# Folding cross attention's key weights into its query weights, and moving the last attention's Q and K projections to the masked-score phase of the next step

**Trace summary.** How to read it: one execution, slowest core, us unless ns; L and a number is a source line. 1 busy time by engine, 2 the same in 40 slices (tenths; PEclk the granted TensorE clock), 3 DMA queues, 4 the chain that set the end, 5 groups by cost and what they waited for, 6 DMA issues and landing times.

```text
span 729.3 us, 17950 instructions
## 1 busy us (share of the span) xinstructions
PE 665.3 (91%) x6176; PEld 492.2 (67%) x6192; DVE 486.3 (67%) x1802; ACT 349.8 (48%) x753; POOL 252.8 (35%) x444
## 2 busy tenths in 40 slices
PE   4788999999999999999999999999999999979764
PEld 3456677777767777677767777767777776657443
DVE  3656486867767686767767686668777686754442
ACT  2134546364634546373644646463654646354321
POOL 3132434352433434343333425243343425224010
PEclk9689999999999999999999999999999999999775
DMA  8935243251606143251605234151605233100000
GB/s 245 252 117 152 66 130 89 88 145 45 188 17 179 51 119 97 80 152 44 187 16 164 67 100 116 66 165 38 193 17 168 65 102 103 44 2 15 2 15 14
DMA packets 46893, 71.38 MB, mean 98 GB/s; under 512 B 3760, under 2 KB 39280, under 8 KB 43760
## 3 DMA queue, kind: packets, MB, share of 16 engines
q1 hardware_dynamic: 46832, 70.67, 32.6%
HBM read 41.30 MB, written 29.36 MB: 97 GB/s over the span
## 4 chain that ended last, share of the span: by engine, by line
PE 77%; DVE 13%; issue 6%; ACT 2%; DMA 1%; POOL 1%; DVEq 0%; SPq 0%; ACTq 0%; POOLq 0%
PE misc L812 10%; PE acc L812 8%; PE misc L818 7%; PE acc L1012 6%; DVE rsum L707 4%; PE misc L1088 4%; PE acc L1065 4%; PE row_ps L879 3%; PE row_ps L812 3%; PE col_ps L985 3%; PE col_ps L1037 3%; PE row_ps L895 2%; DVE XN L780 2%; PE misc L944 2%; PE row_ps L874 2%
## 5 line engine op out<-in xcount | busy, mean ns | idle before, releaser
L674 DVE CUSTOM_DVE_ANT_0 unused<-row_ps,CST 128x256 f32<-128x256 f32 x256 | 92.5, 419 | 7.1 <-issue 6.7
L408 POOL TENSOR_TENSOR parts<-rest,parts 128x512 bf16<-128x512 f32 x32 | 42.3, 1322 | 158.1 <-ACT parts L462 158.1
L415 POOL TENSOR_TENSOR rstd<-vare,minus_half 128x2 f32<-128x2 f32 (+1 forms) x48 | 38.9, 810 | 149.0 <-DVE nmean L601 96.6
L812 PE MATMUL acc<-XT,W 128*128 128x256 f32 x256 | 72.9, 406 | 10.3 <-DMA XT<-in_xT 10.3
L547 ACT ACTIVATE PT<-col_ps 128x512 f32<-128x512 f32 x128 | 69.4, 594 | 26.9 <-PE col_ps L1039 26.1
L400 POOL TENSOR_SCALAR_AFFINE_SELECT PT<-PT 128x512 f32<-128x512 f32 x128 | 82.0, 641 | 0.0
L707 DVE RECIPROCAL rsum<-acc 128x128 f32<-128x128 f32 (+1 forms) x64 | 36.9, 615 | 60.7 <-PE acc L1012 60.7
L812 PEld LDWEIGHTS acc<-XT,W 128*128 128x128 f32 x256 | 48.4, 203 | 21.1 <-issue 10.3
L664 DVE TENSOR_REDUCE nmax<-row_ps 128x4 f32<-128x512 f32 x64 | 43.2, 677 | 20.6 <-PE row_ps L874 10.3
L395 POOL TENSOR_TENSOR pool_fence<-minus_half 128x1 f32<-128x1 f32 x128 | 24.9, 195 | 81.1 <-ACT PT L547 81.0
L1037 PE MATMUL col_ps<-Q,K 128*128 128x256 bf16 x256 | 48.8, 283 | 3.6 <-DVE Q L659 1.6
(11 more groups left out here) (147 smaller groups left out, 1718.3 us busy)
## 6 DMA issues: line engine op xcount, KB each, us to landing
stacks_dram<-parts SPq DMA_DIRECT2D x32, 384.0 KB, 4.2
Q<-stacks_dram SPq DMA_DIRECT2D x16, 768.0 KB, 5.4
K<-stacks_dram SPq DMA_DIRECT2D x16, 768.0 KB, 5.5
stacks_dram<-parts SPq DMA_DIRECT2D x32, 256.0 KB, 3.5
XT<-in_xT SPq DMA_DIRECT2D x16, 256.0 KB, 3.2
stacks_dram<-parts SPq DMA_DIRECT2D x32, 128.0 KB, 2.6
XR<-in_x SPq DMA_DIRECT2D x16, 256.0 KB, 2.8
CT<-in_ctxT SPq DMA_DIRECT2D x16, 256.0 KB, 3.2
```

Source lines behind the costliest of these rows:

```text
L408: nc.gpsimd.tensor_tensor(parts[:, i, 2, :, :].rearrange("p m t -> p (m t)"), rest[:, i, :], parts[:, i, 1, :, :].rearrange("p m t -> p (m ...
L674: last = nc.vector.tensor_tensor_reduce(unused[:, h, :], row_ps[:, j % 2, u * S:u * S + S], mask_last[:], -1.0, 3.0e38, ALU.add, ALU.min, ...
L812: return mm(bank_of(fill)[:, m * S:m * S + n], w[:, k, m * P:m * P + P], xt[:, k, 0:n], start=(k == 0), stop=(k == 1), skip_group_check=True)
```

**Starting point.**

| what | before |
|---|---|
| device time, median of 3 | 728.18 us |
| profiled execution: own time / span | 730.98 us / 729.3 us |
| PE busy | 665.3 us (91%), 6176 matmuls |
| VectorE (DVE) busy | 486.3 us (67%) |
| ScalarE (ACT) busy | 349.8 us (48%) |
| GpSimd (POOL) busy | 252.8 us (35%) |
| chain that ended last | PE 77%, DVE 13%, issue 6%, ACT 2% |
| mean granted TensorE clock | 0.961 |

**Computes.**

```python
# 1: 16 heads of 16, causal window of 128 with a global prefix of 16
x = layernorm(x + self_attention(x) @ w_out.T)
# 2: one head of 256, causal, keys and values from ctx_1024
qp = x @ wq_w.T + wq_b
kp = ctx @ wk_w.T + wk_b
vp = ctx @ wv_w.T + wv_b
w = softmax(where(causal, qp @ kp.T / 16, -inf))
x = layernorm(x + w @ vp)
# 3: 8 heads of 32 on layernorm(x), projections nested by expert
q, k, v = proj(layernorm(x))
x = layernorm(x + (outproj(softmax(q @ k.T / 16) @ v) + x))
```

**Change tried.** The host hands over cross attention's query and key weights untransposed. After step 0 the chip forms the product of the two (`W2qk`), the query weights times the key bias (`Wqbk`) and the bias products (`Bqk`), with 12 matrix products into two banks, copied out by ACT. Per block, the key projection K2 is gone: the query side is projected once with `W2qk` and is multiplied with the context itself. The term that is constant along a row enters the softmax's shift: `query_rows` on DVE reduces X1 times `Wqbk`, and two small operations put it into `bias2`. The third attention's Q and K projections (`C1_qk`) leave the end of the step and stand between the score tiles 1 to 4 of the next step, in other banks. Around them the order changes: P's Q projection comes before cross attention's, V's stands two tiles later, C4 stands after the scores (3,1), C1_v before A4, the first norm's statistics before the first row maxima, and the context is loaded later.

```diff
...
...
@@ -208,17 +214,17 @@
...
-                 "K2": ("m0", "B", act2, N_ACT2, 2), "V2": ("m1", "B", v2_ready, 1, 1),
-                 "X1T": ("m0", "B", act2, N_ACT2, 3), "Q2": ("m0", "B", act2, N_ACT2, 5),
-                 "Pq": ("a0", "P", evac1, N_EV1, 1), "S2": ("m0", "B", act2, N_ACT2, 7),
+                 "V2": ("m1", "B", v2_ready, 1, 1),
+                 "X1T": ("m0", "B", act2, N_ACT2, 1), "QK2": ("m0", "B", act2, N_ACT2, 3),
+                 "Pq": ("a0", "P", evac1, N_EV1, 1), "S2": ("m0", "B", act2, N_ACT2, 5),
...
-                 "C4": ("m0", "C", ln3, N_LN3, 4), "C1q": ("m1", "C1", qk3_ready, N_QK3, 2),
-                 "C1k": ("r0", "C1", qk3_ready, N_QK3, 4), "A4": ("m0", "A", ln1, N_LN1, 2),
+                 "C4": ("m0", "C", ln3, N_LN3, 4), "C1q": ("c0", "C", qk3_ready, N_QK3, 2),
+                 "C1k": ("c1", "C", qk3_ready, N_QK3, 4), "A4": ("m0", "A", ln1, N_LN1, 2),
...
@@ -339,14 +345,16 @@
...
+                    if on("A", t):
+                        wait(sp, proj2, count(4 * a))
...
+                    if on("A", t):
+                        sp.dma_start(CT[:], ctxT[:, :, bass.ds(count(a * S), S)]).then_inc(ctxT_in, 16)
...
-                    wait(sp, v2_ready, count(a))
...
-                    sp.dma_start(CT[:], ctxT[:, :, bass.ds(count(a * S), S)]).then_inc(ctxT_in, 16)
...
@@ -367,6 +375,9 @@
...
+                if fixed(t) and t + 1 >= NB and on("A", t):
+                    sp.wait_ge(proj2, 4 * a)
+                    sp.dma_start(CT[:], ctxT[:, :, a * S:a * S + S]).then_inc(ctxT_in, 16)
...
@@ -492,26 +503,36 @@
...
+            def evacuate3(c, i):
+                act.wait_ge(proj3, 4 * c + 3 + i)
+                for m in range(2):
+                    nc.scalar.activation((Q3, K3)[i][:, m, :], bank_of(("C1q", "C1k")[i])[:, m * S:m * S + S],
+                                         ACT.Identity, bias=B3[:, 2 + i, m:m + 1]).then_inc(qk3_ready, 1)
...
+                if on("C", t):
+                    evacuate3(t - LAG["C"], 0)
...
-                    act.wait_ge(proj2, 5 * b + 1)
-                    biased(K2, 1, "K2")
...
-                    act.wait_ge(proj2, 5 * b + 2)
+                if on("C", t):
+                    evacuate3(t - LAG["C"], 1)
+                if on("B", t):
+                    act.wait_ge(proj2, 4 * b + 1)
...
-                    act.wait_ge(proj2, 5 * b + 3)
+                    act.wait_ge(proj2, 4 * b + 2)
...
-                    act.wait_ge(proj2, 5 * b + 4)
-                    biased(Q2, 0, "Q2")
+                    act.wait_ge(proj2, 4 * b + 3)
+                    biased(QK2, "QK2")
...
-                    act.wait_ge(max2, 3 * b + 3)
+                    act.wait_ge(max2, 4 * b + 4)
...
@@ -710,14 +735,33 @@
                         nc.vector.tensor_tensor(OT3[0:rows, k, t0:t1], acc[0:rows, k, 0, t0:t1],
                                                 rsum3[0:rows, k, t0:t1], ALU.mult).then_inc(norm3, 1)
+            def query_rows(b):
+                dve.wait_ge(x1_ready, 2 * b + 2)
+                nc.vector.memset(fence[:, N_SC1 + 2:N_SC1 + 3], 0.0)
+                for q in range(2):
+                    nc.vector.tensor_tensor_reduce(unused[:, q, :], X1[:, q, :], Wqbk[:], 1.0, 0.0,
+                                                   ALU.mult, ALU.add, rowsum2[:, q:q + 1]).then_inc(rows2, 1)
+                dve.wait_ge(rows2, 4 * b + 2)
+                nc.vector.tensor_scalar(row2[:], rowsum2[:], Bqk[:, 2:3], None, ALU.add).then_inc(rows2, 1)
+                nc.vector.tensor_scalar(row2_16[:], rowsum2[:], Bqk[:, 2:3], 1.0 / 16.0, ALU.add, ALU.mult)\
+                    .then_inc(rows2, 1)
             def run(t, odd):
                 wait_weights(dve, t)
+                if fixed(t) and t == 2:
+                    dve.wait_ge(fold_ready2, 3)
                 if fixed(t) and t == 1:
                     dve.wait_ge(pool_ready, 8)
                     prepare_constants()
                     rest1_of(t, 0, "Pq")
                     rest1_of(t, 1, "Pk")
                 a, b, c1, c = (t - LAG[x] for x in ("A", "B", "C1", "C"))
+                if on("B", t):
+                    dve.wait_ge(ln1, N_LN1 * b + 2)
+                    norm_stats(0, Y1, ln1)
                 for j in range(N_SC1):
                     if on("A", t) and j < 4:
                         row_maxima(j, 4, nmax1[:, 0, 4 * j:4 * j + 4], scores1, N_SC1 * a + j + 1, max1)
...
@@ -725,25 +769,28 @@
                         masked_maxima(j, nmax1, scores1, N_SC1 * a + j + 1)
                     if on("B", t) and j == 0:
-                        dve.wait_ge(ln1, N_LN1 * b + 2)
-                        norm_stats(0, Y1, ln1)
+                        norm_aggregate(0, ln1, N_LN1 * b + 2)
                     if on("B", t) and j == 1:
-                        norm_aggregate(0, ln1, N_LN1 * b + 2)
-                    if on("B", t) and j == 2:
                         norm_moments(0, ln1, N_LN1 * b + 2)
                 if on("A", t):
                     split_max(nmax1, nmaxp1, H1, max1, N_SC1 * a + N_SC1, msplit1, 2 * a)
+                if on("B", t):
+                    query_rows(b)
                 if on("P", t) and not early(t):
                     rest1_of(t, 0, "Pq")
                 if on("C", t):
                     maxima3_first(c, (0, 1))
                 if on("B", t):
-                    dve.wait_ge(proj2, 5 * b + 5)
+                    dve.wait_ge(proj2, 4 * b + 4)
                     for q, (lo, hi) in enumerate(((0, 128), (128, 384))):
                         nc.vector.tensor_reduce(nmax2[:, q:q + 1], bank_of("S2")[:, lo:hi], AX.X, ALU.max,
                                                 negate=True).then_inc(max2, 1)
-                    dve.wait_ge(max2, 3 * b + 2)
-                    nc.vector.tensor_scalar(bias2[:], nmax2[:], 1.0 / 16.0, None, ALU.mult).then_inc(max2, 1)
+                    dve.wait_ge(max2, 4 * b + 2)
+                    dve.wait_ge(rows2, 4 * b + 4)
+                    nc.vector.tensor_tensor(nmaxr2[:], nmax2[:], row2[:], ALU.subtract).then_inc(max2, 1)
+                    dve.wait_ge(max2, 4 * b + 3)
+                    nc.vector.scalar_tensor_tensor(out=bias2[:], in0=nmaxr2[:], scalar=1.0 / 16.0, in1=row2_16[:],
+                                                   op0=ALU.mult, op1=ALU.add).then_inc(max2, 1)
                 if on("C", t):
                     maxima3_first(c, (2, 3))
                     maxima3_last(c)
...
@@ -842,15 +889,23 @@
                 bank_free(pe, t, "Z")
                 turn("Z", Z2).then_inc(proj3, 1)
-            def C1_qk(t, fill, w):
-                c = t - LAG["C1"]
-                pe.wait_ge(xn_ready, 4 * c + 4)
-                bank_free(pe, t, fill)
-                for i in range(4):
-                    last = tokens_by_feature(fill, w, XN, i, P)
-                last.then_inc(proj3, 1)
+            def C1_qk(t, fill, w, m):
+                c = t - LAG["C"]
+                if m == 0:
+                    pe.wait_ge(xn_ready, 4 * c + 4)
+                    bank_free(pe, t, fill)
+                    if fixed(t):
+                        wait(pe, exp1, N_T1 * min(t - LAG["A"], NB))
+                        wait(pe, exp3, N_T3 * c)
+                    else:
+                        pe.wait_ge(exp1, N_T1 * (t - LAG["A"]))
+                for i in range(2):
+                    last = tokens_by_feature(fill, w, XN, 2 * m + i, P)
+                if m == 1:
+                    last.then_inc(proj3, 1)
             def C1_v(t):
+                pe.wait_ge(xn_ready, 4 * (t - LAG["C1"]) + 4)
                 bank_free(pe, t, "C1v")
                 bank = bank_of("C1v")
                 mm(bank[:, 0:D], XN[:, 0, 0:P], W3v[:, 0, :], start=True, stop=False)
...
@@ -931,30 +986,31 @@
...
-                pe.wait_ge(act2, N_ACT2 * (t - LAG["B"]) + 5)
+                pe.wait_ge(act2, N_ACT2 * (t - LAG["B"]) + 3)
...
-                    mm(bank[:, 0:P], Q2[:, k, 0:P], K2[:, k, 0:P], start=False, stop=(k == 1))
+                    mm(bank[:, 0:P], QK2[:, k, 0:P], CT[:, k, 0:P], start=False, stop=(k == 1))
...
-                    last = mm(bank[:, P:P + S], Q2[:, k, P:S], K2[:, k, :], start=False, stop=(k == 1),
+                    last = mm(bank[:, P:P + S], QK2[:, k, P:S], CT[:, k, :], start=False, stop=(k == 1),
...
+                    pe.wait_ge(ctxT_in, 16 * (t - LAG["B"]) + 16)
...
-                pe.wait_ge(act2, N_ACT2 * (t - LAG["B"]) + 7)
+                pe.wait_ge(act2, N_ACT2 * (t - LAG["B"]) + 5)
...
@@ -1098,6 +1154,27 @@
                 mm(bank[:, 0:D], OT3[:, 1, 0:P], W3o[:, 1, :], start=False, stop=True)
                 mm(bank[:, D:D + P], OT3[:, 0, P:S], W3o[:, 0, 0:P], start=True, stop=True).then_inc(attn3, 1)
+            def fold2():
+                pe.wait_ge(weights_in, 16 * 6)
+                pe.wait_ge(const_ready, 1)
+                pe.wait_ge(v1_ready, 1)
+                wide, thin = BANKS["m0"], BANKS["m1"]
```

(122 more changed lines are left out.)

**Effect.** The kernel now needs 5.3% more time.

The changed kernel takes 768.86 us (median of 4 runs, 768.05 to 771.31), where the kernel before, on the same chip, takes 728.62 us (median of 4, 725.29 to 737.71). The ratio formed from all these runs, which is not the quotient of the two medians, is 1.0532, with a 95% interval of 1.0494 to 1.0569. The change makes the kernel 40 us slower, where 717 us was forecast. The profiled execution took 768.05 us, with a span of 766.3 us, against 729.3 us before.

A forecast was written before the change was run, and what follows sets the result against it. PE, 91% busy, was taken to bound the kernel nearly everywhere. Key projection -30, C4's wait -5, A4's wait +17, third score tile +5, folding between steps 0 and 1 +3 gave -10 us, or 718; predicted 717 us, range 701 to 730.

The forecast's parts named there:

- the price of the moves: At the step's end and next scores: A4's wait adds 17 us, the third score tile's 5, C4 saves 5.
- The other term, the key projection: Per block on PE: its eight matmuls, 1.90 us of the chain, come off; 30 us over 16 blocks.
- The key projection's eight matmuls come off the time: In each block's chain on PE: removing them saves 1.90 us, 30 us over 16 blocks.
- A4's second half waits 1.2 us: At the step's end: VectorE's division chain ends 6.3 us after C4, PE has some 5 us of work; 17 us.
- The third score tile waits 0.7 us for the statistics: At the next step's scores: statistics precede the first row maxima; the loop's own gap hides this; some 5 us.
- C4, the third attention's output projection, loses its wait of 0.38 us: C4 moved behind two score tiles: its wait is covered in some 14 steps, saving 5 us.
- VectorE's new operations fall where PE leads: In each step on VectorE: about 1.2 us of new operations, with no cost in the sum.
- The forecast's own way to the other side: Division's chain costs 2.5 us a step, also delaying cross attention's softmax shift: 736 us; slower by over 0.5%: chance 0.10.

The follow-up runs named there:

- the fold alone: Key projection gone and nothing in its place, all orders on PE, DVE and ACT as in the kernel before; 736.11 us, ratio 1.0045.
- The moves alone: Changed kernel with the key projection put back at score tiles 3 and 4 and DVE's row sums removed, new order kept; 792.51 us, ratio 1.0803.

**Why the prediction was wrong.**

The main cause of the slowdown is the move of the third attention's Q and K projections away from the end of the step, with the order on VectorE that went with it. Alone, without the fold, all the moves together made the kernel 8.0% slower (792.5 us against 733.7 beside it; ratio 1.0803, 1.0741 to 1.0865), while the fold alone left it where it was (ratio 1.0045). Those 2.9 us of TensorE work had stood between the products and the output projection A4, and VectorE's chain (residual, last norm, two halves of a division) ran under it. With it gone, A4 waits for the division, and the next step's third score tile for the first row maxima: 20.1 and 21.0 us in the trace of the changed kernel, against 1.0 and 4.7 us before. Moving the last norm's 1.8 us behind the division took 1.7 us off every step without a loop end and brought the ratio from 1.0532 to 1.0187; putting the first norm's statistics back behind the first maxima brought it to 1.0049. A step without a loop end then takes 0.48 us less than before, so that 1.2 us of the moves' 3.6 remain in it against the 1.7 us of the key projection; the steps after a loop end and the last steps use that gain up. No run put the two projections back alone, or C4, or the third attention's V projection, so how the loss divides among the moved pieces of TensorE's list is read from the trace and not tested.

The step of the prediction that failed is the price of the moves. It put them at 17 us for A4's wait and 5 for the third score tile, less 5 for C4: 17 us, or 1.5 us in a step (1.2 + 0.7 - 0.4), and expected less than that where the loop wraps. The moves alone cost 59 us: 3.58 us in a step without a loop end, and 5.6 to 6.6 in each of the four after one. The other term, the key projection, came out about right in the new order.

Point by point:

- **The key projection's eight matmuls come off the time, 1.90 us a block, 30 us in all.** About right for the new order, where the step is 1.66 us shorter with the fold than without (42.47 against 44.13 us), some 27 us over 16 blocks. It is not a property of the fold: in the old order the same eight matmuls filled time that VectorE's maxima set, and removing them took 0.05 us off a step of 40.55. That PE is 91% busy was the wrong argument for it: in the old order part of the busy time was filler.
- **A4's second half waits 1.2 us, 17 us in all.** The mechanism was right: A4's second half started 2.36 us after the first with 0.86 us of work between, 1.5 us lost, and A4's first half started about 0.4 us late as well; the listed waits are 20.1 us. The chain took 7.1 us from C4's end (386.59 to 393.67) and not 6.3. Of the 0.8 us, 0.6 is the second half's multiplication, which took 1.04 us instead of 0.42 while a GpSimd operation of 1.27 us ran beside it, which had come later as long as ScalarE copied the Q and K projections out first; this held in 14 of 16 steps, and wherever the two didn't overlap it took 0.42. That the overlap is the cause was not tested by itself. The forecast took both halves at the 1.95 us that they had before.
- **The third score tile waits 0.7 us for the statistics, and where the loop wraps, the loop's own gap hides it; 5 us.** In the ten steps from 3 to 16 without a loop end ahead of them the wait is 0.63 to 0.73 us, about as said. But at a loop end VectorE pauses 2.4 us, and the statistics come after the pause, not under it. Before, 1.3 us of the third attention's V projection and 0.9 us of the key projection lay over this pause, and TensorE waited 0.9 to 1.35 us. Now it waits 3.0 to 3.1 us, and then runs at half its clock for some 3 us (granted clock 0.50 to 0.54 after all four loop ends), which it did not do before. These four steps grew by 3.8 to 4.4 us each, 1.9 us of which all steps share: 8.7 us are the loop ends' own, where the forecast had nothing. With three of the four loop ends removed the changed kernel gained 0.021 of before's time, the kernel before nothing, though the loop end that was left had become dearer in both.
- **C4, the third attention's output projection, loses its wait of 0.38 us, 5 us.** The wait moved: the score tile that now stands ahead of C4 waits 0.33 us for ScalarE's exponential, a wait that C4's matmuls had covered. From the products before to those behind, the stretch takes 2.73 us against 2.71: nothing was gained.
- **VectorE's new operations fall where PE leads.** Right: with the fold alone the step is not longer than before.
- **Not in the sum:** with nothing between the last products, the last of them waits 0.33 us for GpSimd's mask in each of 16 steps (5.3 us instead of 0.4), and the transposing of the third attention's maxima on TensorE waits in all 16 instead of 3 (5.5 us instead of 2.5).

The account closes roughly. The listed waits named here grew by 48 us ((21.0 - 4.7) + (20.1 - 1.0) + (5.3 - 0.4) + 4.6 + (5.5 - 2.5)), while C4's waits for XN and those for the first XT loads fell by 11 (10.5 to 4.0 and 10.3 to 5.9). Less the 27 us of the key projection (1.66 x 16) that leaves 10 of the 37 us. Another 6 are the half clock: from the third score tile to the end of the masked-score phase it took 12.96 us after a loop end and 11.32 in the next step, 1.6 us more, four times. That leaves some 20. Most of it shows in one middle step, when the starts of the matmuls are compared with those before: A4's halves start 1.5 and 0.4 us late, the third score tile 0.9, the last products with the V projection behind them 0.5, the transposed maxima 0.5, together some 3.7 us, where the listed waits of that step grew by 2.8. So each wait costs 0.1 to 0.3 us more than is listed, 0.9 us a step or about 14 in all; that this is the emptying of the matmul pipeline, which the profile counts as busy, is argued and not measured by itself. Some 6 us stay open.

The forecast's own way to the other side, 736 us by a chain of 2.5 us a step, named the right place and stopped at a fifth of the size; a slower kernel was given 1 chance in 10. Its reason, a later shift of cross attention's softmax, isn't what happened: TensorE's wait for that softmax is 4.2 us in all against 4.0 before.

**What to carry to other kernels.**

Before moving filler, ask at both ends what it covers. For the place that it leaves, list the other engine's chain that ends there, and take that chain apart first; here that means putting the norm, which nobody waits for, behind the division, which A4 waits for. A matmul's time comes back only where TensorE sets the pace, so a busy share of 91% says little; look at what TensorE would wait for if the matmul were gone. At a loop's end, put nothing between VectorE's pause and the result that TensorE waits for, and let TensorE's filler stand over the pause. A chain that is shifted in time also meets other engines: compare how long its operations take before and after, and not only when they start.

**What the runs showed of the hardware.**

- The end of a hardware loop's pass of two steps costs VectorE 2.3 to 2.8 us, in which it waits for nothing that the profile shows (2.32 to 2.81 us before, 2.30 to 2.44 changed, 2.60 once with the fold alone). With four steps in a pass it was 3.58 us in the changed kernel, and TensorE paused as well, 2.82 us there and 1.65 in the kernel before. The Trainium skill gives a compare-and-branch about 108 ns in "Advanced Engine Details and Errata", section "Control Flow Timing"; that can't be the whole of this pause, and what the rest is, no run here shows.
- A wait of TensorE at a loop end can cost more than its length. In the kernel before it waited 0.86 to 1.35 us there, and the granted clock of the next 3 us was 1.00 all four times. In the changed kernel it waited 3.00 to 3.14 us, and the clock was 0.50 to 0.54 (so 1.2 GHz) all four times. The length alone doesn't decide it. With the norm late and the statistics still ahead, waits of 2.97 to 3.26 us were followed by about 0.5 once and by 0.65 to 0.76 three times; with the norm late and the statistics back, waits of 2.33 to 2.49 us were followed by 1.00 twice and by about 0.7 twice, and with the fold alone 1.76 to 2.06 us by 0.50 to 0.82.
- Unrolled steps were slower than those in the loop: 41.2 to 41.3 us against 40.55 in the kernel before with four steps in a pass, 43.0 against 42.48 in the changed one. The two unrolled steps behind the loop of the kernels with two steps in a pass show the same, 41.24 and 43.08 us.
- A VectorE multiplication of 128x256 fp32 took 0.91 to 1.04 us in the 14 cases of the changed kernel in which GpSimd's addition of 128x512 fp32 ran at the same time, and 0.42 to 0.43 us in the other 18. With the moves alone it was 14 and 18 again; with the norm behind the division none overlapped, and all 32 took 0.42 to 0.43.
